# Cross-attention and quantised feed-forward on one core: input transposes and factor spreading moved from TensorE to DMAs, with GpSimd's work placed anew

## The chip, the cores and the metric

The kernel runs on one core of one Trainium2 chip. The metric is the device time of one execution in microseconds. Three runs of the kernel before took 1105.83, 1106.66 and 1107.04 us; the median is 1106.66.

## The reference, cut to what matters

x is 64 x 64 x 256 in float32 (4096 tokens), the context ctx has the same shape. All inputs are float32.

```
n   = layernorm(x)
q   = rms_norm(n @ q_w + q_b, nq_s)          # over all 2048 columns, then 16 heads of 128
k   = rms_norm(ctx @ ki_w + ki_b, nki_s)     # over all 2048 columns
v   = ctx @ vi_w + vi_b
att = softmax(q k^T / sqrt(128)) v           # within each batch of 64 tokens
x1  = x + att @ o_w + o_b
out = x1 + ffn(layernorm(x1))
ffn(z): z = bf16(z); h = bf16(layernorm(z) * ln_w + ln_b)
        h = bf16(quant(h) @ quant(W1)^T + b1); h = bf16(gelu(h))
        h = bf16(quant(h) @ quant(W2)^T + b2); bf16(z + h)
```

quant rounds groups of 32 columns to eight bits with a common exponent. The text branch of the attention has no tokens here (the context has 64, the image branch takes the first 257).

## The kernel before, in words

**Tiles and stages.** A block is 128 tokens (two batches of 64), a tile is four blocks, a head 128 columns. There are 32 blocks and 8 tiles. A setup stage loads the weights, splits each float32 weight into two float16 parts (high and low) and computes the Gram matrices of the q and k weights. The main stage is one program for each engine, written out by hand; every engine runs `body(turn)` for each tile, and in it the 16 heads j = 0 to 15. Four heads make a quad: u = j // 4 is the quad in the tile, s = j % 4 the head in the quad. There are 32 quads, as many as blocks, and in each quad one block is served at each stage beside the heads. Nothing but semaphores orders the engines against each other, and each engine works in the order in which its instructions stand.

**The heads.** For each head TensorE does, in this order: the q product (L923, six products of 512 columns: high by high, high by low, low by high, over two chunks), the scores of the head before (L956), the v product (L970), the k product (L923 again), the attention values of four heads before (L988) and the output product of eight heads before (L1005). ScalarE takes each product out of PSUM as a high float16 part (q_h L1339, v_h L1357, k_h L1359, a_h L1371), VectorE writes the low part (q_l L1920, v_l L1725, k_l L1947, a_l L1965) and adds the output product to x (L1977). The q product of the next head waits for v_l, its scores and v product for k_l, its k product for a_l, and the output product of the same head for q_l, since these share four PSUM banks.

**The softmax** goes over pairs of heads, at even heads: VectorE multiplies the scores by factors (L1938) and takes the maximum (L1941), GpSimd subtracts it (the shift, L1559), ScalarE takes the exponential (L1368), VectorE sums and inverts (L1969, L1971), GpSimd multiplies (the scaling, L1570). At the odd head ScalarE makes probs_h (L1354), GpSimd probs_l (L1585), and SyncE issues two DMA transposes into p_T (L870).

**The factors.** The RMS norms of q and k are never computed from q and k, but from the inputs: TensorE multiplies the block's inputs with the Gram matrices (gram_block, L1037), VectorE turns that into square sums (square_sums, L1751 to L1764), GpSimd takes the power (rms, L1501), VectorE makes a diagonal (key_diagonal, rk_diag L1769), TensorE a product (key_factors, L1080), VectorE f_block (factor_block, L1774), TensorE spreads f_block over the partitions with two products (spread_factors, L1087), and VectorE copies the result into factors (factor_store, L1781).

**The inputs of a block** four blocks ahead are the normed x (xn) and the context (c_in): TensorE transposes them in float32 against the identity (turn_inputs, L1020) into the bank bank_prep, ScalarE writes the high part (inputs_high, L1459) and VectorE the low part (inputs_low, L1725). The bank also serves the gram product, the key factors and the spread factors. The norm of the block after that: VectorE's statistics (ln_block, L1733 to L1738) in head s = 1, GpSimd's power (ln_rstd, L1501) in s = 1 and the norm itself (block_norm, L1525, L1527, L1541) in s = 3.

**The feed-forward** runs five to seven blocks behind: statistics, norms and affine on VectorE and GpSimd, group constants and the minimum of the quantisation on VectorE (quantise_constants, L160 to L163; ff_quantised, L1834), the two roundings on GpSimd (round_groups, L740 and L742, for g_tmp of 128x1024 both in s = 0), the transposed activations by a DMA (turn_mid, L877), the last residual and y_out (result, L1521) on GpSimd.

**SyncE's queue** holds in each quad, in this order: the transposes of the odd pair before, the transpose of the feed-forward's activations, the loads of x and context six blocks ahead, the transposes of the even pair, and the store of y_out. Each waits at the head of the queue until its source is there.

These lines place the parts that the change moves:

```
if s == 0 and late_slot(turn, j) != 0:
    spread_factors(ahead + -1)          # TensorE, L1131
...
if s == 0 and late_slot(turn, j) != 0:
    turn_inputs(ahead, u)               # TensorE, L1150
...
need(pool, gq_done, b + -1, n_blocks)
round_groups(pool, g_tmp, act_out, g_add, b, gq_pool)   # GpSimd, s == 0, between shift and scaling
```

Of the kernel before, what the change touches and what calls it, by code (L numbers as in the profile page):

```python
# [36 lines left out]
P = 128  # L37
# [44 lines left out]
def build(nc, x, ctx_in, q_w, q_b, ki_w, ki_b, vi_w, vi_b, o_w, o_b, nq_s, nki_s,  # L82
# [12 lines left out]
    with ExitStack() as keep:  # L95
# [33 lines left out]
        c_in = sb("c_in", [P, 2, DIM], F32)  # L129
        xn = sb("xn", [P, 2, DIM], F32)  # L130
# [423 lines left out]
def main(nc, k):  # L554
# [12 lines left out]
    with ExitStack() as ctx:  # L567
# [20 lines left out]
        gy = sb("gy", [P, 2 * DIM], F32)  # L588
        ssq, ms, rms = sb("ssq", [P, 2], F32), sb("ms", [P, 2], F32), sb("rms", [P, 2], F32)
# [44 lines left out]
        g_turned = sem("g_turned")  # L634
        q_lo, k_lo, v_lo, av_lo, o_added = (sem(n) for n in ("q_lo", "k_lo", "v_lo", "av_lo", "o_added"))
# [55 lines left out]

        def norm(b, u):

            return norm_of(k, b.first, u)

# [59 lines left out]
        d_early, d_late = k["c_in"][:].rearrange("p u d -> p (u d)").bitcast(BF16), inputs_of(n_tiles)[1][:].rearrange("p u s t -> p (u s t)").bitcast(BF16)  # L755
# [31 lines left out]
        def d_hn_of(lo, hi):  # L787
            return d_span(k["xn"][:, 0, :], d_norms, lo, hi)
# [52 lines left out]
        with nc.Block() as block:  # L841

            @block.sync
            def _(sp):
# [72 lines left out]
            def _(pe):  # L917
# [9 lines left out]
                def q_project(turn, n, j):  # L927
                    if n.exists(n_heads):
                        need(pe, v_lo, n + -1, n_heads)
                        if j == 0:  # L930
                            need(pe, xc_lo, at_tile(turn, BLOCKS, BLOCKS - 1), n_blocks)
                        project(product_bank(j, "q"), wq_h, wq_l, j, 0, turn.first).then_inc(q_mm, 1)
# [77 lines left out]
                def turn_inputs(b, u, bank_p=bank_prep):  # L1010

                    if not b.exists(n_blocks):
                        return
                    need(pe, xn_done, b, n_blocks)
                    pe.wait_ge(c_loaded[u], quarter_count(b, u))
                    if b.first > BLOCKS:
                        need(pe, fs_done, b + -1, n_blocks)
                    for i in range(2 * KC):
                        src = (norm, context)[i // KC](b, u)
                        mm = pe.transpose(bank_p[:, i * P:(i + 1) * P], src[:, (i % KC) * P:(i % KC + 1) * P], ident[:])  # L1020
                    mm.then_inc(xc_mm, 1)

                def gram_block(b, u, bank_p=bank_prep):
# [4 lines left out]
                    need(pe, xc_lo, b, n_blocks)  # L1028
                    if b.first < BLOCKS:
                        pe.wait_ge(gram_lo, 2 * len(GRAM_PARTS))  # L1030
                    if b.first == BLOCKS - 1:
# [50 lines left out]
                def spread_factors(b, bank_p=bank_prep):  # L1082

                    if b.exists(n_blocks):
                        need(pe, fb_done, b, n_blocks)
                        for i in range(2):
                            mm = pe.matmul(bank_p[:, i * SEQ:(i + 1) * SEQ], spread[:, i, :], f_block[:],  # L1087
                                           start=True, stop=True)
                        mm.then_inc(fs_mm, 1)

# [31 lines left out]
                def body(turn):  # L1122
                    for j in range(HEADS):
# [4 lines left out]
                        if late_slot(turn, j) == 1:  # L1128
                            turn_inputs(Item(BLOCKS), 0)
# [200 lines left out]
            def _(act):  # L1330
                def body(turn):
                    for j in range(HEADS):
# [8 lines left out]
                        if late_slot(turn, j) == 1:  # L1341
                            inputs_high(turn, Item(BLOCKS), 0)
# [12 lines left out]
                        if n.exists(n_heads):  # L1355
                            need(act, v_mm, n, n_heads)
                            act.activation(v_h[:, u % 2, s, :], product_bank(j, "v")[:], ACT.Identity).then_inc(v_hi, 1)  # L1357
                            need(act, k_mm, n, n_heads)
# [23 lines left out]
                        if s == 0 and late_slot(turn, j) != 0:  # L1382
                            inputs_high(turn, block_of(turn, u, 4)[0], u)
# [72 lines left out]
                def inputs_high(turn, b, u, bank_p=bank_prep):  # L1456
                    if b.exists(n_blocks):
                        need(act, xc_mm, b, n_blocks)
                        act.activation(inputs_of(b.first // BLOCKS)[0][:, u, :, :].rearrange("p s t -> p (s t)"), bank_p[:],  # L1459
                                       ACT.Identity).then_inc(xc_hi, 1)  # L1460
# [32 lines left out]
            def _(pool):  # L1493
# [48 lines left out]

                def inner_norm(b, u):
# [7 lines left out]
                def body(turn):  # L1551
                    for j in range(HEADS):
                        u, s = j // QUAD, j % QUAD
                        ahead, fresh = block_of(turn, u, 4)[0], block_of(turn, u, -5)[0]
                        pair = at_tile(turn, 8, j // 2 - 1)
# [26 lines left out]
                        if j % 2 == 1 and pair.exists(n_pairs):  # L1582
                            need(pool, probs_hi, pair, n_pairs)
                            need(pool, pl_turned, pair + -1, n_pairs, 16)
                            pool.tensor_tensor(by_half(probs_l), halves_of(probs), by_half(probs_h), ALU.subtract).then_inc(probs_lo, 1)  # L1585
                        if s == 3 and b.exists(n_blocks) and b.first != LAST - 1:
# [10 lines left out]
                        if s == 3:  # L1597
                            block_norm(*block_of(turn, u, 5))
# [124 lines left out]
            def _(dve):  # L1723
# [16 lines left out]
                def inputs_low(b, u, bank_p=bank_prep):  # L1740
                    if b.exists(n_blocks):
                        need(dve, xc_hi, b, n_blocks)
                        in_h, in_l = inputs_of(b.first // BLOCKS)
                        low(in_l[:, u, :, :].rearrange("p s t -> p (s t)"), bank_p[:],
                            in_h[:, u, :, :].rearrange("p s t -> p (s t)"), xc_lo)

# [24 lines left out]
                def factor_block(b, bank_p=bank_prep):  # L1771
                    if b.exists(n_blocks):
                        need(dve, fb_mm, b, n_blocks)
                        dve.tensor_scalar(f_block[:], bank_p[:, 0:SEQ], rms[:, 0:1], float(HEAD) ** -0.5,  # L1774
                                          ALU.mult, ALU.mult).then_inc(fb_done, 1)

                def factor_store(b, block_turn, u, bank_p=bank_prep):
                    if b.exists(n_blocks):
                        need(dve, fs_mm, b, n_blocks)
                        at = (block_turn.value % 2) * TILE + u * P  # L1780
# [428 lines left out]
```

## Time and profile before

| | |
|---|---|
| median of three runs | 1106.66 us |
| the profiled execution, its own time | 1106.80 us |
| its span, first to last instruction | 1105.0 us |
| TensorE busy | 1038.5 us, 94% |
| VectorE busy | 945.6 us, 86% |
| GpSimd busy | 645.1 us, 58% |
| ScalarE busy | 555.6 us, 50% |
| DMA, share of the 16 engines in a mean slice | two to three tenths |

The span is that of the profiled execution, first to last instruction; 1.8 us of its own time lie around it. Rows of the timeline give the start and the length of an instruction in microseconds from the start of the span. TensorE's products are pipelined, so that starts lie closer than the lengths say; in VectorE, ScalarE and GpSimd a next instruction can start up to a tenth of a microsecond before the one ahead has ended. Square brackets hold the idle time of the engine just ahead of an instruction, and what ended it. "x4" merges four instructions in a row.

### The profile page before, as it was taken

Reading aid. Unit: us, or ns where it says so; the run is one execution under the profiler, and the core shown is the slowest. Engines: PE = TensorE matmul, PEld = TensorE weight load, DVE = VectorE, ACT = ScalarE, POOL = GpSimd, SP = SyncE. Lnnn points to the kernel's source line nnn. Section 1 sums busy time; section 2 is a strip of 40 time slices with the busy share of each in tenths; the row PEclk is TensorE's granted clock in tenths of the full one; section 3 lists DMA queues with packets and bytes.
Section 4 is the critical chain, followed back from the end, with each engine's and each line's share of the span. In section 5 each row is a group of like instructions: output and inputs, shape, how many; then the busy total and the mean of one; then the engine's idle time right before and its main releaser. Section 6 shows DMA issues by size and latency. Waiting matters only on the chain.

```text
span 1105.0 us, 25389 instructions
## 1 busy us (share of the span) xinstructions
PE 1038.5 (94%) x9903; PEld 698.4 (63%) x9903; DVE 945.6 (86%) x2121; ACT 555.6 (50%) x852; POOL 645.1 (58%) x758
## 2 busy tenths in 40 slices
PE   7877999999999999999999999999999999999575
PEld 6744656666666666666666666666666666656543
DVE  5988887888888988898888988898888988888695
ACT  3543445455555555554555555554555555555244
POOL 3235443456766666666766666666766666665546
PEclk9999999999999999999999999999999999999879
DMA  9324222222323322422323232323232222212200
GB/s 351 123 72 87 35 43 49 49 50 39 49 58 63 59 63 44 63 54 54 53 54 64 58 57 51 63 54 53 54 54 63 49 54 54 52 37 54 43 1 34
DMA packets 182519, 68.02 MB, mean 62 GB/s; under 512 B 163504, under 2 KB 179456, under 8 KB 181888
## 3 DMA queue, kind: packets, MB, share of 16 engines
q1 hardware_dynamic: 182240, 66.35, 28.7%
q8 instruction: 80, 1.31, 0.5%
q14 instruction: 39, 0.32, 0.1%
q10 hardware_dynamic: 160, 0.04, 0.0%
HBM read 22.06 MB, written 4.19 MB: 24 GB/s over the span
## 4 chain that ended last, share of the span: by engine, by line
DVE 36%; POOL 24%; PE 16%; issue 12%; ACT 6%; DMA 0%; POOLq 0%; SPq 0%; DVEq 0%
PE bank L923 6%; POOL scores L1559 5%; POOL g_tmp L742 4%; POOL g_tmp L740 4%; DVE a_l L1965 4%; DVE q_l L1920 3%; PE bank L970 3%; POOL scores L1570 3%; DVE ff_area L1834 3%; PE bank L1005 2%; DVE v_l L1725 2%; DVE h_expo L160 2%; POOL y_out L1521 2%; DVE row_max L1941 2%; DVE k_l L1947 2%
## 5 line engine op out<-in xcount | busy, mean ns | idle before, releaser
L1339 ACT ACTIVATE q_h<-bank,vecs 128x512 f16<-128x512 f32 x128 | 87.7, 685 | 177.8 <-PE bank L923 177.5
L1965 DVE SCALAR_TENSOR_TENSOR a_l<-bank,vecs,a_h 128x512 f16<-128x512 f32 x124 | 92.6, 747 | 64.8 <-ACT a_h L1371 64.8
L1005 PE MATMUL bank<-wo_h,a_h 128*128 128x256 f16 x480 | 130.7, 272 | 3.7 <-issue 1.0
L1005 PE MATMUL bank<-wo_h,a_l 128*128 128x256 f16 x480 | 130.8, 272 | 0.0
L1005 PE MATMUL bank<-wo_l,a_h 128*128 128x256 f16 x480 | 130.7, 272 | 0.0
L1559 POOL TENSOR_TENSOR scores<-scores,row_max 128x512 f32<-128x512 f32 x63 | 65.6, 1042 | 99.4 <-DVE row_max L1941 99.4
L1357 ACT ACTIVATE v_h<-bank 128x512 f16<-128x512 f32 x128 | 74.8, 584 | 74.4 <-PE bank L970 74.4
L988 PE MATMUL bank<-p_T,v_h 128*128 128x128 f16 x1024 | 100.4, 220 | 11.1 <-issue 11.1
L1725 DVE TENSOR_TENSOR v_l<-bank,v_h 128x512 f16<-128x512 f32 x128 | 87.7, 686 | 22.9 <-ACT v_h L1357 22.4
L988 PEld LDWEIGHTS bank<-p_T,v_h 128*128 128x128 f16 x1024 | 83.2, 99 | 34.0 <-issue 12.1
L956 PE MATMUL bank<-k_h,q_h 128*128 128x64 f16 x1024 | 103.0, 193 | 1.2 <-DVE k_l L1947 1.1
L1359 ACT ACTIVATE k_h<-bank,vecs 128x512 f16<-128x512 f32 x128 | 87.3, 682 | 32.4 <-PE bank L923 32.1
L956 PE MATMUL bank<-k_h,q_l 128*128 128x64 f16 x1024 | 103.1, 193 | 0.0
L956 PE MATMUL bank<-k_l,q_h 128*128 128x64 f16 x1024 | 103.1, 193 | 0.0
L956 PEld LDWEIGHTS bank<-k_h,q_h 128*128 128x128 f16 x1024 | 92.2, 98 | 16.7 <-issue 1.9
L1947 DVE SCALAR_TENSOR_TENSOR k_l<-bank,vecs,k_h 128x512 f16<-128x512 f32 x128 | 95.1, 743 | 8.3 <-ACT k_h L1359 8.0
L1354 ACT ACTIVATE probs_h<-scores 128x512 f16<-128x512 f32 x63 | 39.7, 630 | 123.2 <-POOL scores L1570 123.2
L956 PEld LDWEIGHTS bank<-k_l,q_h 128*128 128x128 f16 x1024 | 90.8, 98 | 14.8
L1920 DVE SCALAR_TENSOR_TENSOR q_l<-bank,vecs,q_h 128x512 f16<-128x512 f32 x128 | 95.0, 742 | 4.0 <-ACT q_h L1339 3.8
L988 PE MATMUL bank<-p_T,v_l 128*128 128x128 f16 x512 | 93.4, 220 | 0.0
L1570 POOL TENSOR_TENSOR scores<-scores,row_inv 128x512 f32<-128x512 f32 x63 | 65.7, 1042 | 44.2 <-DVE row_inv L1971 42.7
L956 PEld LDWEIGHTS bank<-k_h,q_l 128*128 128x128 f16 x1024 | 90.9, 98 | 0.0
(394 smaller groups left out, 3296.5 us busy)
## 6 DMA issues: line engine op xcount, KB each, us to landing
x_ring<-in_x_dram SPq DMA_DIRECT2D x32, 128.0 KB, 2.5
c_in<-in_ctx_dram SPq DMA_DIRECT2D x30, 128.0 KB, 2.2
out_dram<-y_out SPq DMA_DIRECT2D x27, 128.0 KB, 1.7
raw_k<-in_L_xattn_ki_w_dram SPq DMA_DIRECT2D x4, 512.0 KB, 6.1
raw_q<-in_L_xattn_q_w_dram SPq DMA_DIRECT2D x4, 512.0 KB, 11.1
raw_v<-in_L_xattn_vi_w_dram SPq DMA_DIRECT2D x1, 2048.0 KB, 19.8
x_ring<-in_L_xattn_nq_s_dram SPq DMA_DIRECT2D x1, 1024.0 KB, 10.3
ff_area<-in_L_xattn_nki_s_dram SPq DMA_DIRECT2D x1, 1024.0 KB, 12.6
```

The costliest lines, as they stand in the source:

```text
L956: mm = pe.matmul(bank_s[:, cols], q[:, odd, b, :], kk[:, cols], start=not odd and b == 0 and i == 0, stop=bool(odd) and i == 2, skip_group ...
L988: mm = pe.matmul(bank_a[:, b * P:(b + 1) * P], v[:, u, b, s * HEAD:(s + 1) * HEAD], p_T[:, s // 2, p, b, :, (s % 2) * SEQ:(s % 2 + 1) * SE ...
L1005: mm = pe.matmul(bank_o[:, 0:DIM], a[:, quad % 2, h, s * P:(s + 1) * P], w[:, head * DIM:(head + 1) * DIM], start=h == 0 and i == 0, stop= ...
L1339: act.activation(q_h[:, j % 2, :, half], product_bank(j, "q")[:].rearrange("p (b t) -> p b t", t=SEQ), ACT.Identity, bias=vecs[:, j:j + 1] ...
L1357: act.activation(v_h[:, u % 2, s, :], product_bank(j, "v")[:], ACT.Identity).then_inc(v_hi, 1)
L1359: act.activation(k_h[:], product_bank(j, "k")[:], ACT.Identity, bias=vecs[:, HEADS + j:HEADS + j + 1]).then_inc(k_hi, 1)
L1559: pool.tensor_tensor(by_batch(shifted), by_batch(scores), over_keys(row_max), ALU.subtract).then_inc(shift_done, 1)
L1570: pool.tensor_tensor(by_batch(probs), by_batch(expd), over_keys(row_inv), ALU.mult).then_inc(probs_done, 1)
L1725: dve.tensor_tensor(dst, src, high, ALU.subtract).then_inc(done, 1)
L1920: dve.scalar_tensor_tensor(q_l[:, j % 2, :, half], by_batch(product_bank(j, "q")), vecs[:, j:j + 1], q_h[:, j % 2, :, half], ALU.add, ALU. ...
L1947: dve.scalar_tensor_tensor(k_l[:], product_bank(j, "k")[:], vecs[:, HEADS + j:HEADS + j + 1], k_h[:], ALU.add, ALU.subtract).then_inc(k_lo, 1)
L1965: dve.scalar_tensor_tensor(a_l[:, (u - 1) % 2, s, :], product_bank(j, "a")[:], value_bias(j), a_h[:, (u - 1) % 2, s, :], ALU.add, ALU.subt ...
```

## The change

TensorE's spread_factors and its transposes of the inputs go, and with them VectorE's factor_store. f_block is spread by four DMA copies of 64 partitions by 64 columns each, straight into factors. The inputs are split before they are transposed: xn and c_in become two halves of one tile `inputs`; ScalarE writes the high part of a block's 512 columns into split_h (in gy), GpSimd instead of VectorE subtracts it into split_l, and two DMA transposes put both parts where the products read them. On GpSimd the split stands ahead of the shift in s = 0; the second of the two roundings of g_tmp moves from s = 0, between shift and scaling, to s = 1 behind probs_l; the power for the block statistics moves from s = 1 to s = 3. VectorE's block statistics move from s = 1 to s = 2, ahead of the key diagonal. In the first tile the first block prepared here (block 4) is served at other heads: its split behind v_h in head 1, its gram product and square sums at head 2, its key diagonal at head 3. The core of the diff:

```diff
@@ SyncE
+                def spread_factors(b, block_turn, u):
+                    if b.exists(n_blocks) and b.first >= BLOCKS:
+                        need(sp, fb_done, b, n_blocks)
+                        for i in range(2):
+                            at = (block_turn.value % 2) * TILE + u * P + i * SEQ
+                            for half in range(2):
+                                sp.dma_start(factors[half * SEQ:(half + 1) * SEQ, at:at + SEQ],
+                                             f_block[i * SEQ:(i + 1) * SEQ, :]).then_inc(f_spread, 16)
+
+                def turn_inputs(b, block_turn, u):
+                    if b.exists(n_blocks):
+                        if block_turn.first >= 2:
+                            sp.wait_ge(k_mm, HEADS * (block_turn.value - 1))
+                        for dst, src, ready, done in zip(inputs_of(block_turn.first), (split_h, split_l), (xc_hi, xc_lo), (xh_turned, xl_turned)):
+                            need(sp, ready, b, n_blocks)
+                            sp.dma_start_transpose(dst[:, u, :, :], src[:]).then_inc(done, 16)
...
                     for u in range(BLOCKS):
+                        spread_factors(*block_of(turn, u, 3))
+                        turn_inputs(*block_of(turn, u, 4))
                         turn_probs(at_tile(turn, 8, 2 * u - 1))
@@ TensorE
-                        if s == 0 and late_slot(turn, j) != 0:
-                            spread_factors(ahead + -1)
...
-                        if s == 0 and late_slot(turn, j) != 0:
-                            turn_inputs(ahead, u)
                         if s == 0:
                             ff_up(fresh + -1, 0)
+                        if j == gram_slot(turn, u):
+                            gram_block(ahead, u)
                         if s == 1:
-                            gram_block(ahead, u)
                             ff_up(fresh + -1, 1)
@@ ScalarE
-                        if late_slot(turn, j) == 1:
-                            inputs_high(turn, Item(BLOCKS), 0)
+                        if s == 0 and late_slot(turn, j) != 0:
+                            inputs_high(block_of(turn, u, 4)[0], u)
...
+                        need(act, xn_done, b, n_blocks)
+                        act.wait_ge(c_loaded[u], quarter_count(b, u))
+                        if b.first > BLOCKS:
+                            act.wait_ge(xh_turned, turned_count(b + -1))
+                            need(act, gy_step, b + -1, n_blocks, GY_STEPS, 3)
+                        else:
+                            act.wait_ge(gy_step, 3 * BLOCKS)
+                        act.activation(split_h[:], both_inputs(b, u), ACT.Identity).then_inc(xc_hi, 1)
@@ GpSimd
+                def inputs_low(b, u):
+                    if b.exists(n_blocks):
+                        need(pool, xc_hi, b, n_blocks)
+                        if b.first > BLOCKS:
+                            pool.wait_ge(xl_turned, turned_count(b + -1))
+                        pool.tensor_tensor(split_l[:], both_inputs(b, u), split_h[:], ALU.subtract).then_inc(xc_lo, 1)
...
+                        if s == 0 and late_slot(turn, j) != 0:
+                            inputs_low(ahead, u)
                         pair = at_tile(turn, 8, j // 2 - 1)
...
-                            round_groups(pool, g_tmp, act_out, g_add, b, gq_pool)
+                            pool.tensor_tensor(grouped(g_tmp[:]), grouped(act_out[:]), per_group(g_add[:]), ALU.add).then_inc(gq_pool, 1)
...
+                        b = fresh + -2
+                        if s == 1 and b.exists(n_blocks):
+                            need(pool, gq_pool, b, n_blocks, 2, 1)
+                            pool.tensor_tensor(grouped(g_tmp[:]), grouped(g_tmp[:]), per_group(g_add[:]), ALU.subtract).then_inc(gq_pool, 1)
...
+                        if j == gram_slot(turn, u):
+                            rms_power(ahead)
                         if s == 1:
-                            rms_power(ahead)
-                            ln_power(ahead + 1)
...
                         if s == 3:
+                            ln_power(ahead + 1)
                             block_norm(*block_of(turn, u, 5))
@@ VectorE
-                        if s == 0 and late_slot(turn, j) != 0:
-                            factor_store(*block_of(turn, u, 3))
...
-                        if s == 0 and late_slot(turn, j) != 0:
-                            inputs_low(ahead, u)
...
                         if s == 1:
                             ff_inner_stats(*fresh)
-                            square_sums(ahead, u)
+                            if j == gram_slot(turn, u):
+                                square_sums(ahead, u)
                             ff_up_out(fresh[0] + -1, 1)
                             ff_quantised(fresh[0] + -2, gq_pool, g_tmp, g_top, g_q, gq_done)
+                        if s == 2:
                             ln_block(*block_of(turn, u, 5))
-                        if s == 2:
+                        if s == 2 and late_slot(turn, j) != 2:
                             key_diagonal(ahead)
```

The gram product now waits for both transposes (xh_turned, xl_turned) and for the f_block of the block before, the products with factors in VectorE for f_spread, and factor_block for the copies of the block before.

## Rows read from the trace of the kernel before

**Rows 1.** The page, busy time of each engine with its share and instructions.
```profile
PE 1038.5 (94%) x9903; PEld 698.4 (63%) x9903; DVE 945.6 (86%) x2121; ACT 555.6 (50%) x852; POOL 645.1 (58%) x758
```

**Rows 2.** The timeline of ScalarE, q_h: start, length, operation, idle ahead.
```profile
187.87 0.69 ACT L1339 ACTIVATE q_h<-bank,vecs 128x512 f16<-128x512 f32 x1 [2.91 <-PE bank L923]
...
194.43 0.69 ACT L1339 ACTIVATE q_h<-bank,vecs 128x512 f16<-128x512 f32 x1 [0.87 <-PE bank L923]
...
297.96 0.69 ACT L1339 ACTIVATE q_h<-bank,vecs 128x512 f16<-128x512 f32 x1 [0.40 <-PE bank L923]
...
888.20 0.69 ACT L1339 ACTIVATE q_h<-bank,vecs 128x512 f16<-128x512 f32 x1 [0.40 <-PE bank L923]
```

**Rows 3.** The timeline of TensorE in one full quad.
```profile
476.74 0.64 PE L1087 MATMUL bank<-f_block,spread 128*128 128x64 f32 x4
477.21 0.38 PE L970 MATMUL bank<-wv_h,odd_h 128*128 128x512 f16 x1
...
481.89 0.38 PE L1020 MATMUL bank<-ident,xn 128*128 128x128 f32 x2
...
482.33 0.59 PE L1108 MATMUL bank<-w1T,h_T 128*128 128x512 bf16 x2
...
490.76 0.38 PE L923 MATMUL bank<-odd_h,wq_h 128*128 128x512 f16 x1
...
498.18 0.39 PE L923 MATMUL bank<-odd_h,wq_h 128*128 128x512 f16 x1 [0.40 <-DVE v_l L1725]
```

**Rows 4.** The timeline of VectorE in the same quad.
```profile
479.41 0.28 DVE L1781 COPY factors<-bank 128x128 f32<-128x128 f32 x1
...
485.24 0.68 DVE L1725 TENSOR_TENSOR xc_l<-bank,xc_h 128x512 f16<-128x512 f32 x1
...
488.18 0.69 DVE L1725 TENSOR_TENSOR v_l<-bank,v_h 128x512 f16<-128x512 f32 x1 [0.24 <-ACT v_h L1357]
...
491.89 0.42 DVE L1755 CUSTOM_DVE_ANT_0 gy<-gy,xn 128x256 f32<-128x256 f32 x1
...
494.71 0.42 DVE L1733 BATCH_NORM_STATS2 ln_stats<-x_ring 128x6 f32<-128x256 f32 x1
...
495.46 0.74 DVE L1920 SCALAR_TENSOR_TENSOR q_l<-bank,vecs,q_h 128x512 f16<-128x512 f32 x1
...
499.91 0.75 DVE L1965 SCALAR_TENSOR_TENSOR a_l<-bank,vecs,a_h 128x512 f16<-128x512 f32 x1 [1.14 <-ACT a_h L1371]
...
501.74 0.92 DVE L1769 TENSOR_SCALAR rk_diag<-diag_of,rms 128x64 f32<-128x64 f32 x1
...
508.41 0.18 DVE L160 TENSOR_SCALAR g_expo<-g_amax 128x32 int32<-128x32 int32 x1
```

**Rows 5.** The tile rk_diag: its instructions, lengths in ns (min/median/max).
```profile
L1769 DVE TENSOR_SCALAR rk_diag<-diag_of,rms x28: 203/924/952, 73.0 to 905.0; 128x64 f32<-128x64 f32 x28
```

**Rows 6.** The timeline of GpSimd in the same quad.
```profile
478.58 0.79 POOL L1521 TENSOR_TENSOR y_out<-down,x_ring 128x256 f32<-128x256 bf16 x1 [1.36 <-DVE down L1843]
481.09 1.04 POOL L1559 TENSOR_TENSOR scores<-scores,row_max 128x512 f32<-128x512 f32 x1 [1.72 <-DVE row_max L1941]
...
484.08 1.91 POOL L742 TENSOR_TENSOR g_tmp<-g_tmp,g_add 128x1024 f32<-128x1024 f32 x1
...
486.95 0.55 POOL L1501 TENSOR_TENSOR f_rstd<-f_mv,minus_half 128x1 f32<-128x1 f32 x1
...
488.84 1.16 POOL L1585 TENSOR_TENSOR probs_l<-scores,probs_h 128x512 f16<-128x512 f32 x1
...
501.57 1.04 POOL L1570 TENSOR_TENSOR scores<-scores,row_inv 128x512 f32<-128x512 f32 x1
...
507.55 0.72 POOL L1541 TENSOR_TENSOR x_ring<-x_ring,out_bias 128x256 f32<-128x256 f32 x1
```

**Rows 7.** DMA issues from 400 to 648.5 us: count and median us to landing.
```profile
p_T<-probs_l SPq DMA_TRANSPOSE x16, 3.2
```

**Rows 8.** The timeline of SyncE's queue, a load's issue.
```profile
465.11 0.52 SPq L852 DMA_DIRECT2D x_ring<-in_x_dram  x1
```

More of the change, by code:

```diff
@@ L128, in build @@
         x_ring = sb("x_ring", [P, RING * DIM], F32)
-        c_in = sb("c_in", [P, 2, DIM], F32)
-        xn = sb("xn", [P, 2, DIM], F32)
+        inputs = sb("inputs", [P, 2, 2 * DIM], F32)
+        xn, c_in = inputs[:, :, 0:DIM], inputs[:, :, DIM:2 * DIM]
         y_out = sb("y_out", [P, 2, DIM], F32)
@@ L588, in main @@
         gy = sb("gy", [P, 2 * DIM], F32)
+        split_h, split_l = (gy[:, i * DIM:(i + 1) * DIM].bitcast(F16) for i in range(2))
         ssq, ms, rms = sb("ssq", [P, 2], F32), sb("ms", [P, 2], F32), sb("rms", [P, 2], F32)
@@ L690, in quarter_count, with spread_count, turned_count, gram_slot @@
             return b.value * 4 + (16 - 4 * u)
+        def spread_count(b):
+            return 64 * (b.value - BLOCKS + 1)
+        def turned_count(b):
+            return 16 * (b.value - BLOCKS + 1)
+        def gram_slot(turn, u):
+            return 2 if turn.first == 0 and u == 0 else QUAD * u + 1
         def norm(b, u):
             return norm_of(k, b.first, u)
+        def both_inputs(b, u):
+            return k["inputs"][:, u % 2, :]
         def context(b, u):
@@ L787, in d_hn_of @@
         def d_hn_of(lo, hi):
-            return d_span(k["xn"][:, 0, :], d_norms, lo, hi)
+            return d_span(k["xn"][:, 1, :], d_norms, lo, hi)
         def d_hconst_of(i, lo, hi):
@@ L930, in q_project @@
                         if j == 0:
-                            need(pe, xc_lo, at_tile(turn, BLOCKS, BLOCKS - 1), n_blocks)
+                            if turn.first == 0:
+                                pe.wait_ge(xc_lo, BLOCKS)
+                            else:
+                                pe.wait_ge(xh_turned, turned_count(at_tile(turn, BLOCKS, BLOCKS - 1)))
+                                pe.wait_ge(xl_turned, turned_count(at_tile(turn, BLOCKS, BLOCKS - 1)))
                         project(product_bank(j, "q"), wq_h, wq_l, j, 0, turn.first).then_inc(q_mm, 1)
@@ L1008, in out_block @@
                     mm.then_inc(o_mm, 1)
[L1010 to L1021, printed above, removed]
                 def gram_block(b, u, bank_p=bank_prep):
@@ L1080, in key_factors @@
                         pe.matmul(bank_p[:, 0:SEQ], same_batch[:], rk_diag[:], start=True, stop=True).then_inc(fb_mm, 1)
[L1082 to L1089, printed above, removed]
                 def ff_turn_in(b):
@@ L1773, in factor_block @@
                         need(dve, fb_mm, b, n_blocks)
+                        if b.first > BLOCKS:
+                            dve.wait_ge(f_spread, spread_count(b + -1))
                         dve.tensor_scalar(f_block[:], bank_p[:, 0:SEQ], rms[:, 0:1], float(HEAD) ** -0.5,
                                           ALU.mult, ALU.mult).then_inc(fb_done, 1)
[L1777 to L1780, printed above, removed]
-                        dve.tensor_copy(factors[:, bass.ds(at, P)], bank_p[:, 0:P]).then_inc(fs_done, 1)
                 def ff_stats(b, block_turn, u):
@@ L1891, in first_factors @@
                     dve.wait_ge(fs_done, 1)
-                    for semaphore in (rms_pow, diag_done, fb_mm, fb_done, fs_mm, fs_done):
+                    for semaphore in (rms_pow, diag_done, fb_mm, fb_done):
                         dve.sem_inc(semaphore, BLOCKS - 1)
@@ L1935, in body @@
                             need(dve, s_mm, n + -1, n_heads)
-                            need(dve, fs_done, at_tile(of_tile, BLOCKS, BLOCKS - 1), n_blocks)
+                            if of_tile.first == 0:
+                                dve.wait_ge(fs_done, 1)
+                            else:
+                                dve.wait_ge(f_spread, spread_count(at_tile(of_tile, BLOCKS, BLOCKS - 1)))
                             need(dve, probs_lo, pair + -1, n_pairs)
@@ L1948, in body @@
                                                      ALU.add, ALU.subtract).then_inc(k_lo, 1)
+                        if late_slot(turn, j) == 3:
+                            key_diagonal(ahead)
                         if late_slot(turn, j) == 0:
@@ L1982, in body @@
                             ff_up_out(fresh[0] + -1, 0)
+                        if j == 2 and turn.first == 0:
+                            square_sums(ahead, u)
                         if s == 1:
                             ff_inner_stats(*fresh)
-                            square_sums(ahead, u)
+                            if j == gram_slot(turn, u):
+                                square_sums(ahead, u)
                             ff_up_out(fresh[0] + -1, 1)
                             ff_quantised(fresh[0] + -2, gq_pool, g_tmp, g_top, g_q, gq_done)
+                        if s == 2:
                             ln_block(*block_of(turn, u, 5))
-                        if s == 2:
+                        if s == 2 and late_slot(turn, j) != 2:
                             key_diagonal(ahead)
```

33 lines of the change are left out of this document (16 added, 17 removed).

## The prediction

> **What bounds the kernel now.** I read the page's busy shares first, then the starts of ScalarE's q_h, then TensorE's order of time inside one quad (four heads, with one block of 128 tokens prepared beside them), and last the places where VectorE and GpSimd stand. TensorE is busy 94% of the span, VectorE 86%, GpSimd 58% [rows 1]. Between the q_h of head 1 in the first full quad and the same head 19 quads later lie 590.24 us [rows 2], so a full quad takes 31.07 us. A head without extras takes 6.56 us where the feed-forward isn't running yet (187.87 to 194.43 [rows 2]). Head 2 of a full quad has no extras on TensorE either, and takes 498.18 - 490.76 = 7.42 us [rows 3]. So TensorE stands some 0.85 us in it: for q_l before the output product, and for v_l at the next q product, which its row names. TensorE's own work in a full quad is thus 31.07 - 0.85 = 30.22 us. The other engines matter only where TensorE waits for them, or where they would be too slow for a shorter quad.
>
> **TensorE, removed.** Spreading the factors takes 476.74 to 477.21 = 0.47 us, and the four input transposes 481.89 to 482.33 = 0.44 us [rows 3]; work stands straight before and after both. Each full quad has one of each, so 0.91 us goes and 29.31 us is left. The gram product keeps its place and its cost.
>
> **VectorE, removed.** The factor copy (0.28 us long) and the low half of the inputs (0.68 us) go [rows 4]; the next instruction starts 0.08 before such a one ends, so they free 0.20 and 0.59 us. The block statistics move from head 1 to head 2: from 494.71 to 495.46 they take 0.75 us just ahead of the q_l and v_l that TensorE waits for in head 2 [rows 4]. After head 1 VectorE therefore arrives 1.54 us earlier, against TensorE's 0.91. The difference is 0.63 us, and the longer part of the 0.85 is 0.57 (7.42 less 6.56, less 0.29 before the output product), so I take the whole 0.85 as gone. What could stay of it: nothing to 0.85 us a quad.
>
> **What the moved statistics cost at their new place.** In head 2 rk_diag starts at 501.74 [rows 4] and lasts 0.92 us, where its shortest is 0.203 [rows 5]. GpSimd's scaling of the scores runs from 501.57 to 502.61 [rows 6], and rk_diag ends only when that has. The Trainium skill, SBUF — State Buffer, section "Who interferes with whom", has a rule for it: VectorE and GpSimd share a port pair, which whoever starts first holds for a whole instruction; the trace agrees. The statistics (0.75 us) will stand ahead of rk_diag, inside the time that it waits anyway. I cost them at nothing; without that cover they would cost 0.75.
>
> **VectorE's loop.** It stands 1.14 us for a_h twice a quad (once before 499.91 [rows 4]), while row_max, GpSimd's shift, ScalarE's exponential and a_h run. I keep both, since nothing of that chain gets shorter. Its other stand, 0.24 us for v_h in head 1 (some 0.33 from start to start) before 488.18 [rows 4], goes, see below. VectorE alone then needs 31.07 - 0.33 - 1.54 = 29.20 us a quad. That is just under TensorE's 29.31, so small additions decide.
>
> **GpSimd, added and moved.** (a) The low half of the inputs is most like that of the probabilities, 1.16 us (488.84 [rows 6]). It stands between y_out and the shift. These start at 478.58 and 481.09 [rows 6]; less the factor copy, 2.31 us lie between them, and 0.79 for y_out, 1.16 and 0.08 of semaphores fill 2.03. Cost nothing, with 0.28 to spare; bounds nothing, and, were it as long as a rounding (1.91, at 484.08 [rows 6]), 0.5 us. (b) The second rounding leaves its place between shift and scaling in head 0. The scaling then waits for row_inv alone, 0.9 us earlier than now; probs_h and v_h move up, and VectorE's 0.33 us goes. The rounded result is due only at the end of head 1. (c) The power for the statistics moves from a free place in head 1 to head 3, ahead of the block norm. A power is 0.55 us (486.95 [rows 6]), 0.6 with its semaphore. Now the norm's last operation runs from 507.55 to 508.27 [rows 6], and g_expo starts at 508.41 [rows 4], just behind it. Afterwards it would run to 508.9. G_expo is a tensor_scalar like rk_diag, would be held to there and free VectorE at 508.95 instead of 508.63: **plus 0.32 us** in VectorE's loop. Bounds: nothing, if it slips into a gap, and 0.55, the whole power.
>
> **ScalarE.** The high half is an activation of the same shape, read from SBUF, some 0.6 us before v_h in head 0. Its inputs are written about when q_h ends, and VectorE's v_l comes two us after v_h. Nothing; at most the 0.33 us for v_h in another head stays.
>
> **SyncE's queue.** Per quad four copies of 16 KB and two transposes of 128x512 are added, behind the store of y_out and ahead of the transposes of the odd pair's probabilities. A copy takes the queue about 0.5 us (465.11 [rows 8]), and a transpose of twice the size lands 3.2 us after its issue [rows 7]. Y_out ends at 479.37, 4.6 us after TensorE began the quad. The copies are issued by 6.6, and two transposes one strictly after the other land by 13.0. The gram product that waits for them is due 7.11 + 6.57 = 13.7 us after the start (heads 0 and 1 without the removed work). Probs_h for the next transpose is ready at some 11.5, and by then the queue is free. Nothing, with 0.7 us to spare in the dearest case. The factors are needed only in head 2. The loads behind them move back by under 5 us and are asked for two blocks ahead.
>
> **The sum.** VectorE's loop is 29.20 + 0.32 = 29.52 us. Part of it is covered, since ScalarE's table load and v_h tie head 2 to TensorE; following both through a quad I get q_l of head 1 late by 0.17 us for TensorE's output product, and a period of 29.31 + 0.17 = **29.48 us**. Saved are 31.07 - 29.48 = 1.59 us in each of 19 full quads, 30.2 us. Of the other 9 quads that prepare a block (the first ones, with the weights or without the feed-forward, and the last) I take TensorE's 0.91, less in the first, 7.4 us. The first two are bound by VectorE's work on the weights; TensorE's waits there pass on to another wait, so I take none of them. The last four quads prepare nothing and stay, as does the tail. The profiled execution took 1106.80 us (0.14 over the median of 1106.66), and 1106.80 - 37.6 = **1069.2 us**.
>
> **Rivals.** *TensorE without a gap:* g_expo isn't held and the lags fit; period 29.31, 19 x 1.76 + 7.4 = 40.8, 1066 us, and 1062 with something of the first quads' waits. For: every wait found is under 0.6 us. Against: g_expo misses a free port by 0.5 us. *The port is held in head 1 too:* probs_l, 0.9 us earlier than 488.84, and the rounding behind it end at 491.0; VectorE's products of the square sums (two SBUF inputs each), now at 491.89 [rows 4], start at 490.97, 0.59 and 0.33 earlier. With GpSimd a little later they wait up to its 1.91 us; with half of it VectorE's loop is 30.5, the saving 0.57 a quad, 19 x 0.57 + 7.4 = 18.2, 1088.6 us. For: rk_diag. Against: the order in time has to slip by almost a microsecond. By the same section of the Trainium skill a VectorE instruction with two SBUF inputs waits for a GpSimd instruction that reads SBUF; the trace doesn't show these products beside one. *Smaller leftovers* (the shift pushed by the split, a v_l still late, g_expo held longer): period 29.8 to 30.2, 1.07 a quad, 1079 us. *Slower than before:* the inputs' transposes delay those of the probabilities. P_T's low half of the odd pair, ready at 490.00 (488.84 + 1.16), lands near 493.2 and is needed 4.6 us into head 2, at 495.4, 2.1 us later. If the split ends more than 4 us late, copies and transposes (2.0 + 2.5) stand ahead of probs_h; TensorE then waits 2.4 us a quad against 1.59 saved, 0.8 x 19 = 15.4 more, less 7.4: 1115 us. Against: GpSimd idles 1.72 us ahead of its shift now (481.09 [rows 6]). *No change:* gain and new waits cancel, 1106.7.
>
> **How the numbers follow.** Forecast 0.42, no gap 0.20, leftovers 0.18, port in head 1 0.12, slower 0.05, no change 0.03. The range 1062 to 1088 holds the first three and most of the fourth, 0.9 by these numbers and about 0.8 with what I may have missed. 0.2% is about what a measurement of this kernel can tell from none: faster 0.92, same 0.03, slower 0.05.
>
> **What would show it.** Right: q_h of one head repeats every 29.3 to 29.6 us; head 2 takes under 6.8 us; rk_diag is short behind the statistics; g_expo takes 0.4 to 0.6 us instead of 0.18; the gram product doesn't wait for the transposes. Wrong: products of the square sums at over 0.6 us, a shift that starts only when the split has ended, TensorE standing before the values or the gram product, or a period above 30.

## The result, and the profile after

The kernel after takes 1072.99 us (median of 4 runs, 1070.56 to 1074.92), the kernel before 1106.24 in the same comparison: a ratio of 0.970 (95% interval 0.9675 to 0.9721). Forecast were 1069, between 1062 and 1088. The profiled execution took 1071.92 us, its span is 1070.1.

The busy times of the engines, from the page of the kernel after, against [rows 1]:

```profile
PE 1006.2 (94%) x9625; PEld 674.1 (63%) x9679; DVE 913.4 (85%) x2065; ACT 558.5 (52%) x852; POOL 694.8 (65%) x786
```

TensorE lost 32 us of busy time, VectorE 32; GpSimd, the engine that had room, gained 50, and ScalarE 3.

Two starts of q_h, head 0 of the first full quad and head 0 of the quad 19 further on, from ScalarE's timeline of the kernel after:

```profile
282.14 0.69 ACT L1359 ACTIVATE q_h<-bank,vecs 128x512 f16<-128x512 f32 x1 [2.50 <-PE bank L961]
...
845.83 0.69 ACT L1359 ACTIVATE q_h<-bank,vecs 128x512 f16<-128x512 f32 x1 [2.50 <-PE bank L961]
```

(845.83 - 282.14) / 19 = 29.67 us a full quad, against 31.07 [rows 2]: 1.40 us less each, 26.5 us in all. What lies ahead of them, eight quads, gives 7.8 us in this execution and 5.8 in a second profiled one of the same kernel (its 19 full quads agree, 29.66 us), so this part is not known to better than 2 us. What lies behind gives some 0.5. Together that is the 34.9 us between the profiled executions. The four heads of such a quad, from q_h to q_h, now take 7.11, 8.33, 6.56 and 7.61 us. Head 2 is down from 7.5 to 6.56, as in a head without waits; head 0 lost the 0.91 us. But head 1 takes 8.33, 0.33 more than the 8.00 that it took before and that its work needs.

What happened on VectorE and GpSimd in one full quad of the kernel after (timelines; TensorE starts this quad's heads 0 to 2 at 458.95, 466.06 and 474.40):

```profile
461.44 0.53 DVE L160 TENSOR_SCALAR g_expo<-g_amax 128x32 int32<-128x32 int32 x1
462.01 0.18 DVE L162 TENSOR_SCALAR g_add<-g_expo 128x32 f32<-128x32 f32 x1
...
470.83 0.74 DVE L1950 SCALAR_TENSOR_TENSOR q_l<-bank,vecs,q_h 128x512 f16<-128x512 f32 x1
471.52 0.69 DVE L1767 TENSOR_TENSOR v_l<-bank,v_h 128x512 f16<-128x512 f32 x1
...
475.24 0.42 DVE L1790 CUSTOM_DVE_ANT_0 gy<-gy,inputs 128x256 f32<-128x256 f32 x1
...
476.93 1.22 DVE L1864 TENSOR_TENSOR ff_area<-g_tmp,g_top 128x1024 bf16<-128x1024 f32 x1
...
482.56 0.75 DVE L1997 SCALAR_TENSOR_TENSOR a_l<-bank,vecs,a_h 128x512 f16<-128x512 f32 x1 [1.18 <-ACT a_h L1393]
...
484.39 0.42 DVE L1775 BATCH_NORM_STATS2 ln_stats<-x_ring 128x6 f32<-128x256 f32 x1
...
485.13 0.25 DVE L1804 TENSOR_SCALAR rk_diag<-diag_of,rms 128x64 f32<-128x64 f32 x1
```

```profile
459.20 0.55 POOL L1526 TENSOR_TENSOR ln_rstd<-ln_mv,minus_half 128x1 f32<-128x1 f32 x1
...
461.21 0.73 POOL L1566 TENSOR_TENSOR x_ring<-x_ring,out_bias 128x256 f32<-128x256 f32 x1
463.01 0.79 POOL L1546 TENSOR_TENSOR y_out<-down,x_ring 128x256 f32<-128x256 bf16 x1 [1.07 <-DVE down L1873]
463.76 1.15 POOL L1573 TENSOR_TENSOR gy<-inputs,gy 128x512 f16<-128x512 f32 x1
465.33 1.04 POOL L1595 TENSOR_TENSOR scores<-scores,row_max 128x512 f32<-128x512 f32 x1 [0.41 <-DVE row_max L1972]
...
473.38 1.91 POOL L1625 TENSOR_TENSOR g_tmp<-g_tmp,g_add 128x1024 f32<-128x1024 f32 x1
...
477.17 1.39 POOL L1526 TENSOR_TENSOR g_rstd<-g_mv,minus_half 128x1 f32<-128x1 f32 x1
```

Four things are to be seen here. The statistics at 484.39 stand ahead of rk_diag, which is down from 0.92 us [rows 4] to 0.25 and still ends just behind GpSimd's scaling (484.22, 1.04 us), so the statistics cost nothing. G_expo (the group exponents of the quantisation) is up from 0.18 [rows 4] to 0.53 us; it starts at 461.44 and ends 0.03 us after GpSimd's 461.21 + 0.73 = 461.94, an operation that the power at 459.20, new in this head, has pushed over it. The split fits between y_out and the shift with 0.41 us to spare. And the products of the square sums last 0.42 us as before [rows 4].

TensorE, head 1 of that quad: the output product waits for q_l, which ends at 471.57, and starts 0.10 us behind it. (The profile names no releaser here; that the product needs q_l stands in the kernel.)

```profile
471.67 0.27 PE L1047 MATMUL bank<-wo_h,a_h 128*128 128x256 f16 x1 [0.19 <-issue]
```

ScalarE, head 2. In the kernel before, the exponential waited for GpSimd's shift with its table loaded:

```profile
498.67 0.63 ACT L1368 ACTIVATE scores<-scores 128x512 f32<-128x512 f32 x1 [0.99 <-POOL scores L1559]
```

In the kernel after it starts straight behind the table load, and ScalarE works without a gap from q_h of head 2 to the a_h that VectorE's a_l at 482.56 waits for:

```profile
475.90 0.69 ACT L1359 ACTIVATE q_h<-bank,vecs 128x512 f16<-128x512 f32 x1 [3.25 <-PE bank L961]
476.60 1.28 ACT L1367 ACT_TABLE_LOAD   x1
477.89 1.06 ACT L1367 ACTIVATE ff_area<-ff_area 128x1024 bf16<-128x1024 bf16 x1
478.86 0.58 ACT L1377 ACTIVATE v_h<-bank 128x512 f16<-128x512 f32 x1
479.33 0.68 ACT L1381 ACTIVATE k_h<-bank,vecs 128x512 f16<-128x512 f32 x1
480.03 1.28 ACT L1390 ACT_TABLE_LOAD   x1
481.32 0.63 ACT L1390 ACTIVATE scores<-scores 128x512 f32<-128x512 f32 x1
481.86 0.67 ACT L1393 ACTIVATE a_h<-bank,vecs 128x512 f16<-128x512 f32 x1
```

SyncE's queue in the same quad, the added DMAs in front of the odd pair's transpose (the four copies take 2.39 us in most quads, 3.23 in this one):

```profile
463.82 0.35 SPq L939 DMA_DIRECT2D out_dram<-y_out  x1
464.22 3.23 SPq L898 DMA_DIRECT2D factors<-f_block  x4
467.55 1.22 SPq L907 DMA_TRANSPOSE xc_h<-gy  x1
468.81 1.26 SPq L907 DMA_TRANSPOSE xc_l<-gy  x1
471.08 1.23 SPq L889 DMA_TRANSPOSE p_T<-probs_h  x1
```

### The profile page after: what moved, and what is told of

Same layout as the page of the kernel before. It is cut to its first block, busy times and chain, and to the rows that moved or that the text cites. A ratio compares the mean times of both kernels' runs of the same rounds, so it can differ in the third digit from the quotient of the medians.

```text
span 1070.1 us, 25158 instructions
## 1 busy us (share of the span) xinstructions
PE 1006.2 (94%) x9625; PEld 674.1 (63%) x9679; DVE 913.4 (85%) x2065; ACT 558.5 (52%) x852; POOL 694.8 (65%) x786
## 4 chain that ended last, share of the span: by engine, by line
PE 76%; DVE 10%; POOL 3%; issue 3%; ACT 1%; DMA 1%; SPq 0%; POOLq 0%; DVEq 0%
PE bank L961 27%; PE bank L1047 14%; PE bank L1012 13%; PE bank L998 7%; PE bank L1030 7%; PE bank L1071 2%; PE bank L1143 2%; PE bank L1133 2%; DVE k_l L1978 1%; DVE a_l L1997 1%; PE bank L1215 1%; DVE v_l L1767 1%; DVE q_l L1950 0%; PE bank L1114 0%; DVE gram_row L2110 0%
## 5 line engine op out<-in xcount | busy, mean ns | idle before, releaser
L1377 ACT ACTIVATE v_h<-bank 128x512 f16<-128x512 f32 x128 | 74.8, 584 | 33.2 <-PE bank L1012 33.2
```

## The experiments

All times are medians, with the ratio to the kernel before, as measured beside them (1106.2 to 1106.5 us), and its 95% interval. "Quad" is the mean of the same 19 full quads in the profiled execution.

| kernel | us | ratio | quad |
|---|---|---|---|
| before | 1106.2 | | 31.07 |
| after | 1073.0 | 0.970 (0.9675 to 0.9721) | 29.67 |
| order only | 1092.2 | 0.988 (0.986 to 0.989) | 30.44 |
| DMA part only | 1096.9 | 0.991 (0.988 to 0.994) | 30.85 |
| after, statistics in head 1 | 1086.3 | 0.983 (0.980 to 0.986) | 30.37 |
| after, both roundings in head 0 | 1090.4 | 0.986 (0.984 to 0.988) | 30.47 |
| after, power in head 2 | 1067.1 | 0.964 (0.962 to 0.967) | 29.32 |
| the same, copies twice | 1085.3 | 0.979 (0.976 to 0.982) | 30.38 |
| the same, split late | 1097.0 | 0.991 (0.988 to 0.994) | 30.52 |
| after, gram product twice | 1098.7 | 0.992 (0.990 to 0.995) | 30.66 |
| power in head 2, gram product twice | 1091.9 | 0.987 (0.986 to 0.989) | 30.31 |

**Is it g_expo that holds head 1?**

```diff
-                        if s == 3:
+                        if s == 2:
                             ln_power(ahead + 1)
+                        if s == 3:
                             block_norm(*block_of(turn, u, 5))
```

> The kernel after, with GpSimd's power for the block statistics at the end of head 2 instead of ahead of the block norm in head 3. Theory A (VectorE's loop bounds the quad, and g_expo held by GpSimd is a part of it): g_expo falls from 0.53 to 0.18 us, TensorE's 0.33 us stand ahead of the output product of head 1 goes, head 1 takes 8.00 us, a full quad 29.31 us instead of 29.62, and 19 full quads save 5.9 us: about 1067 us. Rival B (head 2's exponential behind ScalarE's table load ties the quad, not g_expo): the quad stays at 29.6 us and the time at 1073, though g_expo is short.

Measured: 1067.12 us (1063.32 to 1069.83), quad 29.32, head 1 at 7.98 to 8.00 us in most quads. From the timelines of this kernel:

```profile
458.60 0.18 DVE L160 TENSOR_SCALAR g_expo<-g_amax 128x32 int32<-128x32 int32 x1
```

```profile
452.84 0.55 POOL L1526 TENSOR_TENSOR ln_rstd<-ln_mv,minus_half 128x1 f32<-128x1 f32 x1
453.54 1.15 POOL L1621 TENSOR_TENSOR probs_l<-scores,probs_h 128x512 f16<-128x512 f32 x1 [0.16 <-ACT probs_h L1374]
...
457.73 0.73 POOL L1566 TENSOR_TENSOR x_ring<-x_ring,out_bias 128x256 f32<-128x256 f32 x1
```

The power now stands in the 0.74 us in which GpSimd waited for probs_h, and x_ring's operation ends at 458.46, ahead of g_expo. All 0.35 us of the hold come back as 0.35 us of quad. Theory A holds. As this version beats both kernels, it was run again beside the kernel after:

> The kernel after once more, unchanged, on the chip of the next run, for a direct comparison: 1073 us, full quad 29.6 to 29.7.

> The kernel with the power in head 2 once more. If the 0.34 us a quad are real, it is 5.5 to 9 us below the kernel after on the same chip, 1067 us; if its lower time was another chip's doing, they are within 2 us of each other.

Measured: the kernel after 1073.3 us (1070.73 to 1074.73), with the power in head 2 1064.66 us (1064.33 to 1066.53), 8.6 less on the same chip, ratio to before 0.963 (0.9616 to 0.9643). 19 x 0.35 = 6.6 us of it are in the full quads; the other 2 lie among the first quads, which differ by that much between executions of one kernel.

**Are the statistics hidden?**

```diff
-                        if s == 2:
+                        if s == 1:
                             ln_block(*block_of(turn, u, 5))
```

> The kernel after, with VectorE's block statistics back in head 1. Theory A (they are hidden in head 2 by the time that rk_diag is held, and cost their full 0.75 us in head 1): rk_diag lasts 0.9 us again, the full quad takes 29.62 + 0.7 = 30.3 us, and the kernel 13 us more, about 1086. Rival B (VectorE has slack ahead of head 2, so the place doesn't matter): quad at most 29.75, time 1073 to 1075.

Measured: 1086.33 us, quad 30.37, and rk_diag's median is 0.924 us again. Moving 0.75 us of work by one head costs 0.70 us a quad: theory A.

**Does the rounding's place matter?** The kernel after, with `round_groups` back between shift and scaling in s = 0.

> The kernel after, with both roundings of GpSimd again between shift and scaling in head 0. Theory A: the scaling starts 0.85 us later, v_l of head 1 waits for v_h behind probs_h, VectorE's loop grows by 0.8, the full quad takes 30.4 us and the kernel 14 us more, about 1087. Rival B (only the 0.24 us wait of the kernel before comes back, the rest is slack): quad 29.9 us, about 1078.

Measured: 1090.35 us, quad 30.47. VectorE's row in head 1:

```profile
479.54 0.69 DVE L1763 TENSOR_TENSOR v_l<-bank,v_h 128x512 f16<-128x512 f32 x1 [0.84 <-ACT v_h L1377]
```

The 0.84 us is what theory A put there, and nearly all of it (0.80) is in the quad: 15.3 us in 19 of them. Of the other 4.5 us between the two profiled executions 2.5 lie ahead of the full quads and 2.0 behind them.

**Each part alone.** First the three moves on the kernel before, then the kernel after with the three moves undone.

> The kernel before with the three moves alone (second rounding to head 1, statistics to head 2, their power to head 3); the transposes and the spreading stay on TensorE. Theory A (TensorE's work 30.22 us and VectorE's loop 29.97 + 0.32 = 30.29 us bound the quad): full quad 30.3 us, 0.75 less than before, about 1092 us. Rival B (TensorE's 0.85 us stand comes from the transposes' place, not from VectorE): quad 31.0, time 1106. Rival C (the moves alone give most of the gain): below 1085.

> The kernel after with all three moves undone: the transposes, the spreading and the split on DMAs, ScalarE and GpSimd alone. Theory A (TensorE's 0.91 us is only worth something while VectorE can follow; with the scaling late and the statistics in head 1 it can't): from the quads of the two runs before, 30.47 + 0.71 - 0.32 = 30.86 us a full quad, about 1096 us. Rival B (the two parts of the change simply add, 0.91 us from each quad for the DMA part): quad 30.15 us, about 1082.

Measured: 1092.22 us and quad 30.44 for the order alone; 1096.85 us and quad 30.85 for the DMA part alone. Alone they save 0.63 and 0.22 us a quad, together 1.40. In the kernel without the moves TensorE's 0.91 us fewer are mostly given back, to v_l and to q_l (waits 7.2 and 13.1 us between 300 and 860). The DMA part takes work from VectorE too, 0.20 and 0.59 us, but there v_l's wait for v_h grows from 4.3 to 14.1 us in the same stretch, since the scaling is still late. In the kernel with the moves alone the waits of head 2 are gone (6.57 us), but TensorE's own 30.22 us are not reached: head 1 takes 8.22 us instead of 8.00, since there too g_expo is held and the output product waits for q_l:

```profile
470.72 0.54 DVE L160 TENSOR_SCALAR g_expo<-g_amax 128x32 int32<-128x32 int32 x1
...
480.91 0.74 DVE L1925 SCALAR_TENSOR_TENSOR q_l<-bank,vecs,q_h 128x512 f16<-128x512 f32 x1
```

```profile
481.75 0.27 PE L1005 MATMUL bank<-wo_h,a_h 128*128 128x256 f16 x1
```

**How much room has the queue?** On the kernel with the power in head 2, since TensorE has no other stand there.

```diff
                                 sp.dma_start(factors[half * SEQ:(half + 1) * SEQ, at:at + SEQ],
                                              f_block[i * SEQ:(i + 1) * SEQ, :]).then_inc(f_spread, 16)
+                                sp.dma_start(spread[half * SEQ:(half + 1) * SEQ, i, 0:SEQ],
+                                             f_block[i * SEQ:(i + 1) * SEQ, :]).then_inc(f_spread, 16)
```

> The kernel with the power in head 2 (quad 29.32 us, TensorE without a gap), and each of the four factor copies issued a second time, into the tile spread that nobody reads any more: SyncE's queue is held 3.2 us longer ahead of the input transposes. Theory A (the gram product waits for whatever stands ahead in the queue once its 0.6 us of margin are used): TensorE stands 2 to 2.7 us ahead of the gram product, the full quad takes 31.3 to 32.0 us, 1105 to 1118 us. Rival B (the transposes land with several us to spare): quad 29.3, 1067 us.

Measured: 1085.31 us (1081.57 to 1090.88, the slowest being the profiled one), quad 30.38 on average. Time and quad are outside what either theory gave: the stand ahead of the gram product differs from quad to quad, the shortest quads take 29.4 us, the two longest 33.2. TensorE's waits between 300 and 860 us (us, times, longest):

```profile
PE bank L1074 <- issue: 12.9, 14, 2.1
```

The four more copies hold the queue for some 2.6 us (0.64 each), and the margin turned out about as large. In most quads the gram product starts 2.6 us after the low part's transpose was issued, and TensorE stands nothing to 0.2 us if the eight copies went through the queue at 0.64 us each, and 0.5 to 1.0 us if that took longer, mostly since one copy held it for 1.1 to 1.6 us. In the three quads with the longest stands (1.8 to 2.1 us) the copies were quick, but the gram product starts 4.1 to 4.7 us after that issue: there the transpose landed late. What makes a copy or a landing slow was not shown.

**The slower rival.** On the kernel with the power in head 2, the split moved behind the scaling.

```diff
-                        if s == 0 and late_slot(turn, j) != 0:
-                            inputs_low(ahead, u)
                         pair = at_tile(turn, 8, j // 2 - 1)
...
                                                ALU.mult).then_inc(probs_done, 1)
+                        if s == 0 and late_slot(turn, j) != 0:
+                            inputs_low(ahead, u)
```

> The kernel with the power in head 2, and GpSimd's split of the inputs behind the scaling of head 0 instead of ahead of the shift, some 6.5 us later. Theory A: the low part's transpose is issued 12.3 us into the quad and lands at 15.5 or 16, where the gram product is due at 13.7; TensorE stands 1.8 to 2.3 us, the quad takes 31.1 to 31.6 us, 1100 to 1110 us. Rival B (as in the prediction's slower case, the probabilities' transposes behind it cost more than the gram product): TensorE stands ahead of the attention values and not the gram product. Rival C (slack): 1067 us.

Measured: 1097.01 us, quad 30.52, most quads 30.31. Queue and TensorE in one of them:

```profile
485.81 1.19 SPq L907 DMA_TRANSPOSE xc_l<-gy  x1
487.10 1.26 SPq L889 DMA_TRANSPOSE p_T<-probs_h  x1
488.81 1.23 SPq L889 DMA_TRANSPOSE p_T<-probs_l  x1
```

```profile
488.34 0.27 PE L1071 MATMUL bank<-gram_h,xc_h 128*128 128x256 f16 x1 [0.88 <-issue]
```

It is the gram product that waits, and head 1 takes 1.0 us more in most quads, until the low part lands 2.5 us after its issue; the attention values never wait. So this is the mechanism of theory A with half its size (a landing of 3.2 us was assumed). Some 10 us more are ahead of the full quads.

**Had TensorE slack in head 1?**

```diff
-                    for g in range(2):
+                    for g in [g for _ in range(2 if b.first >= BLOCKS else 1) for g in range(2)]:
```

> The kernel after, with the gram product of each block from block 4 on computed twice into the same bank: 0.99 us more of TensorE in head 1 and nothing else. Theory A (the kernel after is bound by VectorE's loop, TensorE stands 0.33 to 0.35 us a quad and can take that much for nothing): quad 29.65 + 0.99 - 0.35 = 30.3 us, about 1086 us. Rival B (TensorE is the bound and pays it all): quad 30.65 us, about 1092. Rival C (VectorE waits for the gram product, and both pay): above 1092.

Measured: 1098.72 us, quad 30.66: the full 0.99 us, rival B's figure, and the same again in six of the nine other quads that prepare a block (in the first three the executions differ too much to tell), which makes the time longer than B gave. Theory A fell. VectorE's rows in head 1 and head 2:

```profile
486.66 0.69 DVE L1786 TENSOR_TENSOR gy<-bank,gram_row 128x512 f32<-128x512 f32 x1 [0.56 <-PE bank L1071]
...
495.05 0.75 DVE L1997 SCALAR_TENSOR_TENSOR a_l<-bank,vecs,a_h 128x512 f16<-128x512 f32 x1 [1.52 <-ACT a_h L1393]
```

ScalarE in head 2:

```profile
492.52 1.28 ACT L1390 ACT_TABLE_LOAD   x1
493.81 0.63 ACT L1390 ACTIVATE scores<-scores 128x512 f32<-128x512 f32 x1
```

VectorE now waits 0.56 us for the gram product, but that wait decides nothing, since behind it VectorE still waits for a_h, 1.52 us instead of 1.18. A_h comes late because the exponential of head 2 hangs on ScalarE's table load, and that on TensorE's start of head 2. TensorE's stand ahead of the output product is still there (4.3 us in 18 waits between 300 and 860, against 4.6 in 19). So the 0.33 us of the kernel after were no slack. They were one stretch of a ring, a chain of waits that comes back to where it began, on which the gram product lies too: output product and gram product of head 1, q product of head 2, q_h, the table loads around the feed-forward's activation, exp, a_h, a_l, VectorE's heads 3 and 0 with g_expo among them, the softmax of head 0 (row_max, shift, exp, a_h, a_l), q_l of head 1, and the output product again. The links are read from the rows and the kernel's waits; what changing two of them costs or gives, g_expo and the gram product, was measured.

> The kernel with the power in head 2 and the gram product computed twice. The kernel after paid the whole 0.99 us of it (quad 30.66), though TensorE stood 0.35 us there. Theory A (the gram product lies on VectorE's path, square sums wait for it, so it and the held g_expo come one after the other): 29.32 + 0.99 = 30.31 us a quad, 0.35 below the same test on the kernel after, about 1093 us. Rival B (in the kernel after the doubled product hid g_expo's hold, and both kernels end alike): 30.66 us, 1099.

Measured: 1091.94 us, quad 30.31. The 0.99 us come on top of 29.32, and g_expo's hold is worth 0.35 us with the longer product too: theory A's number. Its reason, the square sums, isn't what the rows above show; the path is the ring over a_h.

## Why the prediction was right, and where a step missed

The mechanism was right: TensorE's 0.91 us, both waits of head 2, the hidden statistics, the scaling's earlier start (0.86 us, forecast 0.9), the split ahead of the shift, and the new hold of g_expo at its forecast place and size (0.57 us from start to start against 0.22, so 0.35; 0.32 was forecast). G_expo is held by a GpSimd operation that started before it. By the Trainium skill, SBUF — State Buffer, section "Who interferes with whom", whoever issues first keeps the shared ports for its whole instruction. The trace agrees, and GpSimd's g_rstd shows it from the other side: it starts at 477.17 while VectorE's minimum with two SBUF inputs runs (from 476.93, 1.22 us), and lasts 1.39 us instead of 0.55.

Of the signs that were to show it, one missed narrowly: q_h repeats every 29.61 us in most quads, where 29.3 to 29.6 was given. The others came.

The step that missed is in the sum, "part of it is covered, since ScalarE's table load and v_h tie head 2 to TensorE". I let the lags absorb half of g_expo's hold and took 0.17 us of stand in head 1. Measured are 0.33, and 0.13 more in every fourth quad and 0.35 in one, together the 29.67 against 29.48. (The 0.13 and the 0.35 are there without the hold too, 29.40 and 29.62 against 29.27; their cause is open.) The tie to the table load is no cover: it closes the ring, so whatever is added to VectorE between head 2 and the q_l of head 1 is paid whole. The runs with the power in head 2 show it, 0.35 us back for 0.35 taken. 19 x 0.19 = 3.6 us were lost against the forecast. The nine other quads that prepare a block gave 8.5 us instead of 7.4, the quads behind them 0.6, and the tail behind those lost 0.8, both forecast as nothing. So the profiled execution was 2.7 us above its forecast, with part of the miss made up by quads that themselves differ by 2 us between executions: that is luck.

In the queue two sizes were off in opposite directions: a copy takes it 0.60 us or more, not 0.5, and a transpose of 128x512 mostly lands in 2.5 us, not 3.2. Forecast were 0.7 us to spare in the dearest case; it is some 2.5 us in the usual one. The slower rival's place was wrong: a late split stops the gram product first, not the attention values. The lock in head 1 didn't come, but only just: VectorE's products start at 475.24, GpSimd's rounding ends at 475.29, and no row there is longer than before. No run moved the rounding later, so what a real overlap would cost stays open. That rival's own time, 1088.6 us, also lay just above the stated range, which held about half of it and not most.

## What to carry to other kernels

Where two engines are within 2% of each other, shedding work gives little while a wait of the other stays (0.22 of TensorE's 0.91 us here, with VectorE held up by v_h): look for what the other can shed or move in the same stretch, and judge the pair. Before calling an idle stretch slack, close the ring: if what stands behind the idle stretch leads back, over other engines, to the instruction that the stretch waits for, there is no slack, and work added on that way costs its whole length. And when an operation moves on GpSimd, check what VectorE does at the *end* of everything behind it: a 0.55 us power put into a free head cost 0.35 us a quad by pushing another operation over a tensor_scalar of VectorE, and a gap of 0.74 us one head earlier took it for nothing.

## What the runs showed of the hardware that I had not expected

A tensor_scalar of 128x32 elements on VectorE lasts 0.18 us alone and 0.53 with a GpSimd operation still running; a small one with 128x1 elements (ln_mv, 0.15 us) beside GpSimd's scaling is not lengthened. The reverse, a GpSimd power held from 0.55 to 1.39 us by a VectorE minimum, costs nothing here only since GpSimd idles 1.66 us behind it. A DMA transpose of 128x512 in float16 holds SyncE's queue as long as one of twice the size (the high parts 1.22 against 1.24 us in the median), though it lands sooner (2.5 against 3.2 us in the median of all). Those into odd_h and odd_l took 3.6 and 3.1 us in the profiled execution of the kernel after and 2.5 with the power in head 2; the slowest single one, with the copies twice, took 4.6.
